# Nine tiles of a graph aggregation fetched row by row from SyncE instead of by GpSimd's gather

## The chip, the cores and the metric

The kernel runs on one core of a Trainium2 chip. The time is that of the whole program on the device, in microseconds (us), median of the runs shown. One execution was recorded by the hardware profiler.

## What is computed

Two graph layers over 6250 nodes with 256 features and 106,250 edges, sorted by destination; 6250 of the edges are self loops. All numbers are fp32.

```
# layer 0
msg_sum = segment_sum(x[src], dst)            # the first aggregation
deg     = segment_sum(1, dst)
x1 = layernorm(x + concat([x, msg_sum / max(deg, 1)]) @ W0.T + b0)
# layer 1: graph attention, 8 heads of 32
xp = x1 @ W;  a_src, a_dst, a_edge from xp, xp, edge_attr @ W_e
alpha = leaky_relu(a_src[src] + a_dst[dst] + a_edge)
attn  = softmax of alpha over the edges of each dst
y = layernorm(x1 + segment_sum(xp[src] * attn, dst) + bias) * gamma + beta
out = layernorm(x1 + y)
```

## The kernel before

The program has two stages, one after the other (a third, for lists of edges that are not as even as expected, is skipped when a flag says so). The change touches the first alone.

**Tiles.** The 100,000 edges without the self loops are cut into 782 tiles of 128 (`USED0`). For tile t, `src0[:, t // 128, t % 128]` holds, one per partition, the source nodes of its 128 edges. A gather fetches those 128 rows of x, 1 KB each, into a ring of 8 batches of 4 tiles in SBUF (`ring`, line 331). VectorE builds a 0/1 matrix that says which node of the current window each edge belongs to (`strips`, line 731, one instruction for 4 tiles). TensorE multiplies the two and adds into PSUM (line 566), one block of 128 nodes per bank; a tile whose window reaches over two blocks has two multiplications. The 257th column of the source is 1.0 and counts the degree. There are 49 blocks; each closes 16 tiles after the one before.

**The order of the work.** Every engine's program is unrolled by hand over the same slots, t = 0 to 795, one per tile. What is done for a block is placed some slots after the tile that closes it (`due(t, lag)`), and each engine waits on semaphores for what it needs.
- GpSimd (lines 321 to 334) only gathers: one indirect DMA per tile. Before the first tile of a batch it waits until TensorE has finished the batch that held the same part of the ring (`summed`), 32 tiles earlier.
- TensorE (from line 505) waits at the first tile of each batch for the four gathers (`gathered[r]`) and for the 0/1 matrices. In between it does the work of a block (transposes, products with the weights) and that of the edge features.
- SyncE (lines 395 to 425) issues, in slot order, the loads of edge features (line 379, one each 14 slots), the loads of x blocks (line 384), and the stores of four tables per block (lines 419, 420, 424, 425). Before each it waits for the engine that makes the data or frees the buffer. Edge features loaded in a slot are first used 25 slots later.
- VectorE prepares the lists of sources. The first chunk of 128 tiles is made at the start. The others come in three pairs of chunks from slot 18 on, ten slots a pair (`pair_step`, `pack`, `close_up`, `keep`, `unpack`): the edges of a tile lie in one partition of `packed`, source number and node number in one integer, and are then turned by TensorE into `src0`.

**Register loads.** In the second stage SyncE reads 16 integers at a time from SBUF into registers (`tile_bases`, line 128; the q-th such load starts at word 15q of `base_row`) and issues 16 DMAs whose DRAM address comes from one of these registers (line 981, 32 rows of 32 bytes each).

**Buffers.** Most tiles are carved from one large SBUF tensor, the arena, in order of the `carve` calls; `dprev` and `srcf` (7 x 128 words each) are used in slots 4 to 17 alone. In the built program `arena` begins at byte 69,024 of each partition and `base_row` at byte 27,264.

Of the kernel before, what the change touches and what calls it, by code (L numbers as in the profile page):

```python
# [5 lines left out]
P = 128  # L6
N, D, E, EDIM = 6250, 256, 106250, 64
HEADS = 8
C = D // HEADS
GROUP = 16  # L10
# [6 lines left out]
CHUNKS = 7  # L17
ROWS = CHUNKS * P
ACC = BLOCKS * P + P
XROW = D + HEADS  # L20
# [12 lines left out]
STRIPS = 12  # L33
# [3 lines left out]
i32 = mybir.dt.int32  # L37
ALU = mybir.AluOpType
ACT = mybir.ActivationFunctionType
AX = mybir.AxisListType  # L40
ENGINE = mybir.EngineType
# [24 lines left out]
USED0 = -(-EDGES0 // P)  # L66
# [8 lines left out]
NUMBER = 8192  # L75
# [10 lines left out]
def blocks_of0(j):  # L86

    return range(max(window_lo0(j), 0) // P, min(window_lo0(j) + REACH0 - 1, BLOCKS * P - 1) // P + 1)
# [12 lines left out]
def wait(engine, semaphore, value):  # L101

    if isinstance(value, int) and value <= 0:
        return
    engine.wait_ge(semaphore, value)
# [29 lines left out]
def gnn_kernel(nc, x, src, dst, edge_attr, w0, b0, w1, w_e, att_src, att_dst, att_edge, bias, gamma, beta, out):  # L135
    ctx = ExitStack()
    with ctx:
# [51 lines left out]
        BATCH = 4  # L189
# [45 lines left out]
        att_b = carve(3, D)  # L235
        prod = carve(3, D)

        SUM, CONST = PS[0:2], PS[2]
        TE, AE, TURN, YB, WB = PS[3:8]
        last_rows = N - (BLOCKS - 1) * P  # L240
# [15 lines left out]
        with ExitStack() as phase:  # L256
            def psem(name):
                return phase.enter_context(nc.semaphore(name))
# [3 lines left out]
            ends_blank, taken_loaded, rows_loaded, next_loaded = psem("ends_blank"), psem("taken_loaded"), psem("taken_rows_loaded"), psem("next_loaded")  # L262
            packed_ready, packed_turned, packed_read, indices_made = psem("packed_ready"), psem("packed_turned"), psem("packed_read"), psem("indices_made")
            placed = psem("edges_numbered")
            src_cast, windows_made, rel_made, jumps_made, cuts_made = psem("src_cast"), psem("windows_made"), psem("rel_made"), psem("jumps_made"), psem("cuts_made")
            prep_turned, prep_copied = psem("prep_turned"), psem("prep_copied")
            flagged, self_ready, weights_made = psem("jumps_summed"), psem("w_self_ready"), psem("weights_made")
# [24 lines left out]
            def pair_step(t):  # L292
                n, k = divmod(t - PAIR_FROM, PAIR_PACE)
                return (n, k) if 0 <= n < len(PAIRS) else (n, None)

            @block.gpsimd
            def _(pool):

                nc.gpsimd.iota(tile_no, [[P, CHUNKS]], base=0, channel_multiplier=1,
                               allow_small_or_imprecise_dtypes=True).then_inc(numbered, 1)  # L300
                nc.gpsimd.memset(taken_in[:, 0, 6, :], 0)
                nc.gpsimd.memset(taken_in[:, 1, 6, :], N)
                nc.gpsimd.memset(taken_in[0:1, 0, 0, 0:MARGIN], 0)
                nc.gpsimd.memset(taken_in[0:1, 1, 0, 0:MARGIN], -MARGIN).then_inc(ends_blank, 1)
                nc.gpsimd.memset(ints[:, 0, 6, :], 0)
                nc.gpsimd.memset(ints[:, 1, 6, :], N)
                nc.gpsimd.memset(ints[:, 2, 6, :], N)
                nc.gpsimd.memset(ints[0:1, 2, 0, 0:1], -1)
                nc.gpsimd.memset(next_in[:, CHUNKS - 1, :], N).then_inc(blank, 1)
                nc.gpsimd.memset(ident[:, :], 0.0).then_inc(made, 1)  # L310
                pool.wait_ge(made, 1)
                nc.gpsimd.affine_select(out=ident[:, :], in_=ident[:, :], compare_op=ALU.not_equal, fill=1.0,
                                        base=0, pattern=[[-1, P]], channel_multiplier=1).then_inc(made, 1)
                nc.gpsimd.iota(iota[:, :], [[1, P]], base=0, channel_multiplier=0,
                               allow_small_or_imprecise_dtypes=True)
                nc.gpsimd.memset(ones[:, :], 1.0)
                nc.gpsimd.memset(v_edge[:, :], 0.0)
                nc.gpsimd.memset(ring[:, :, :, D:XROW], 1.0).then_inc(made, 1)
                nc.gpsimd.iota(place, [[P * P, CHUNKS], [1, P]], base=0, channel_multiplier=P,
                               allow_small_or_imprecise_dtypes=True).then_inc(placed, 1)  # L320

                for t in range(USED0):
                    b, r = t // BATCH, t // BATCH % SLOTS0
                    if t == 0:
                        pool.wait_ge(indices_made, 1)
                    for n, (first, _) in enumerate(PAIRS):
                        if t == first * P:
                            pool.wait_ge(indices_made, n + 2)
                    if t % BATCH == 0:
                        wait(pool, summed, BATCH * (b - SLOTS0 + 1))  # L330
                    nc.gpsimd.indirect_dma_start(  # L331
                        out=ring[:, r, t % BATCH, 0:D], out_offset=None, in_=x[:, :],
                        in_offset=bass.IndirectOffsetOnAxis(ap=src0[:, t // P, t % P:t % P + 1], axis=0),
                    ).then_inc(gathered[r], 16)

            @block.sync
            def _(sp):
# [54 lines left out]
                    load_x(n)  # L392


                for t in range(USED0 + TAIL):
                    if t == 15:
                        sp.wait_ge(hot_ready, 1)
                        sp.dma_start(adst_dram[BLOCKS * P:ACC, :], strips[:, 0, 0:HEADS]).then_inc(zeros_out, 16)
                        sp.wait_ge(prep_copied, 8)
                        sp.dma_start(bases_dram[:, :], base_row[:, :]).then_inc(bases_stored, 16)  # L400
                    if t == PAIR_FROM:
                        sp.wait_ge(jumps_made, 1)
                        load_edges(0)
                        load_edges(1)
                    if t == PAIR_FROM + 3 * PAIR_PACE + CHUNKS:
                        sp.wait_ge(cuts_made, 1)
                        sp.dma_start(seg_dram.ap().rearrange("(c t) f -> t c f", c=CHUNKS), segment.rearrange("p c a e -> p c (a e)")).then_inc(cuts_stored, 16)
                    s, k = edge_step(t)
                    if k == RELOAD and s + 2 < GROUPS:
                        sp.wait_ge(te_ready, 2 * s + 2)  # L410
                        load_edges(s + 2)
                    c = due(t, DRAIN + 1)
                    if c is not None and c + 2 < BLOCKS:
                        sp.wait_ge(rdeg_made, c + 1)
                        load_x(c + 2)
                    c = due(t, TABLES + 1)
                    if c is not None:
                        sp.wait_ge(tables_made, c + 1)
                        sp.dma_start(x1_bias_dram[c * P:(c + 1) * P, :], x1_bias[:, c % 2, :]).then_inc(x1_stored[c % 2], 16)
                        sp.dma_start(x1_beta_dram[c * P:(c + 1) * P, :], x1_beta[:, c % 2, :]).then_inc(x1_stored[c % 2], 16)  # L420
                    c = due(t, COPY_WIDE + 1)
                    if c is not None:
                        sp.wait_ge(wide_copied, c + 1)
                        sp.dma_start(xp_dram[c * P:(c + 1) * P, :], x_wide[:, c % 2, 0:XROW]).then_inc(wide_stored[c % 2], 16)
                        sp.dma_start(adst_dram[c * P:(c + 1) * P, :], x_wide[:, c % 2, XROW:WIDE]).then_inc(wide_stored[c % 2], 16)
# [7 lines left out]
            def _(pe):  # L433
# [78 lines left out]
                for t in range(USED0 + TAIL):  # L512
# [41 lines left out]
                    if t < USED0:  # L554
                        if t == 0:
                            pe.wait_ge(made, 3)
                        b, r = t // BATCH, t // BATCH % SLOTS0
                        if t % BATCH == 0:
                            pe.wait_ge(gathered[r], 16 * (BATCH * (b // SLOTS0) + min(BATCH, USED0 - t)))
                            pe.wait_ge(hot_ready, b + 1)  # L560
                        for c in blocks_of0(t):
                            if t == OPENS0[c]:

                                wait(pe, staged_ready, c - 1)
                            at = strip_at0(t, c)
                            last = nc.tensor.matmul(SUM[c % 2][:, 0:D + 1], strips[:, t % STRIPS, at:at + P], ring[:, r, t % BATCH, 0:D + 1],  # L566
                                                    start=(t == OPENS0[c]), stop=(t == CLOSES0[c]))
                        last.then_inc(summed, 1)

# [76 lines left out]
            def _(dve):  # L646
# [32 lines left out]
                def keep(n):  # L679
                    nc.vector.tensor_copy(kept[:, 0:n, :], packed[:, 0:n, 0:P]).then_inc(packed_ready, 1)  # L680
# [148 lines left out]
                for t in range(USED0 + TAIL):  # L829
# [7 lines left out]
                        add_identity()  # L837
                    if t == 17:
                        make_flag()
                    n, k = pair_step(t)  # L840
                    if k == 0:
                        if n == 0:
# [3 lines left out]
                        close_up(2, k - 1)  # L846
                    if k == BITS:
                        keep(2)
                    if k == PAIR_PACE - 1:
                        unpack(n + 1, PAIRS[n][0], 2)  # L850
                    if PAIR_FROM + 3 * PAIR_PACE <= t < PAIR_FROM + 3 * PAIR_PACE + CHUNKS:
# [801 lines left out]
```

## Time and profile before

| | |
|---|---|
| median of 3 runs | 2133.14 us (2128.96 to 2136.32) |
| the profiled execution | 2129.82 us |
| its span, first to last instruction | 2128.3 us |
| mean granted clock of TensorE | 0.917 |
| busy: TensorE / VectorE / ScalarE / GpSimd | 82% / 48% / 23% / 72% |
| gathers of the first stage | 782, mean 951 ns |
| end of the first stage's sums | about 1019 us |

Busy time is time in an instruction; register work and the issue of DMAs are not counted in it, so SyncE has no share. "Granted clock" is the share of its full clock that TensorE was given. A row of a line's instructions gives their number, the minimum, median and maximum duration in ns, and the first and last start in us. "Idle until" counts the time that the engine stood still before such an instruction, by what ended it; "issue" is time in which it waited for nothing that the profile shows.

### The profile page before, as it was taken

How to read it: one execution, taken by the hardware profiler on the slowest of the kernel's cores; microseconds unless marked ns; L12 is line 12 of the kernel's file. 1: busy time of each engine (PE TensorE's matmuls, PEld its weight loads, DVE VectorE, ACT ScalarE, POOL GpSimd, SP SyncE). 2: the span in 40 equal slices, each digit the busy share in tenths (PEclk: the TensorE clock that was granted, in tenths of full speed). 3: DMA queues.
4: the chain of work that ended last, by engine and by line, in shares of the span. 5: the costliest groups of instructions: out<-in, count | busy, mean ns of one | idle time of the engine just before them, and what ended most of it. 6: DMA issues, size and time to landing. Idle time of an engine off the chain costs nothing.

```text
span 2128.3 us, 27303 instructions
## 1 busy us (share of the span) xinstructions
PE 1748.1 (82%) x8553; PEld 1453.7 (68%) x8553; DVE 1026.8 (48%) x2646; ACT 481.3 (23%) x929; POOL 1533.5 (72%) x1634
## 2 busy tenths in 40 slices
PE   2688999999999899899377887878888888887885
PEld 1577877878878777777266666666666766666664
DVE  5842222222222222222256667767666766667765
ACT  1122222222222222222112222222222222222221
POOL 4777777777777777777477777777777777777770
PEclk9899999999999999999678789999888978898987
DMA  5466666666666566654344555555555545555550
GB/s 130 134 178 163 168 165 165 162 160 163 166 163 170 158 166 161 163 161 138 99 128 132 142 137 141 138 131 145 141 137 141 138 132 143 140 139 137 142 128 24
DMA packets 300038, 307.04 MB, mean 144 GB/s; under 512 B 190763, under 2 KB 248019, under 8 KB 299892
## 3 DMA queue, kind: packets, MB, share of 16 engines
q0 software_dynamic: 77424, 214.93, 37.2%
q1 hardware_dynamic: 220754, 88.50, 16.0%
q10 hardware_dynamic: 1714, 1.84, 0.4%
q8 instruction: 71, 1.16, 0.2%
q14 instruction: 75, 0.61, 0.1%
HBM read 277.61 MB, written 27.45 MB: 143 GB/s over the span
## 4 chain that ended last, share of the span: by engine, by line
PE 27%; DVE 14%; POOL 4%; issue 4%; ACT 2%; DMA 0%; DVEq 0%; POOLq 0%
PE bank L1058 22%; POOL arena L963 4%; DVE arena L1112 3%; PE bank L1026 1%; PE bank L1019 1%; DVE arena L1100 1%; DVE bank L1198 1%; DVE arena L1204 1%; DVE arena L1202 1%; ACT L1072 1%; DVE arena L1226 1%; DVE arena L1224 1%; DVE bank L1221 1%; ACT bank L1080 1%; DVE arena L1148 0%
## 5 line engine op out<-in xcount | busy, mean ns | idle before, releaser
L963 POOL DMA_INDIRECT arena<-xp_dram,srcT x831 | 786.8, 947 | 274.0 <-issue 238.6
L331 POOL DMA_INDIRECT arena<-in_x,arena x782 | 743.3, 951 | 263.4 <-issue 218.7
L1058 PE MATMUL bank<-arena 128*128 128x264 f32 x2622 | 730.0, 431 | 37.4 <-DVE arena L1112 37.2
L566 PE MATMUL bank<-arena 128*128 128x257 f32 x2524 | 636.5, 387 | 20.8 <-DMA arena<-in_x,arena 20.7
L1058 PEld LDWEIGHTS bank<-arena 128*128 128x128 f32 x2622 | 535.0, 214 | 139.1 <-issue 45.5
L566 PEld LDWEIGHTS bank<-arena 128*128 128x128 f32 x2524 | 460.6, 192 | 84.6 <-DMA arena<-in_x,arena 19.9
L731 DVE TENSOR_TENSOR arena<-bank,arena 128x312 f32<-128x312 f32 x196 | 94.5, 483 | 579.4 <-PE bank L566 579.2
L1112 DVE TENSOR_TENSOR arena<-arena,bank 128x1280 f32<-128x1280 f32 x167 | 244.8, 1466 | 0.0
L509 PE MATMUL bank<-ident,arena 128*128 128x128 f32 x294 | 62.1, 293 | 74.1 <-ACT arena L634 39.2
L501 PEld LDWEIGHTS bank<-v_edge,arena 128*128 128x128 f32 x832 | 109.2, 192 | 5.5
L509 PEld LDWEIGHTS bank<-ident,arena 128*128 128x128 f32 x294 | 35.1, 146 | 108.4 <-ACT arena L622 51.2
L501 PE MATMUL bank<-v_edge,arena 128*128 128x16 f32 x832 | 99.9, 252 | 0.0
L1100 DVE TENSOR_TENSOR arena<-bank,relS 128x375 f32<-128x375 f32 x167 | 90.0, 540 | 16.8 <-PE bank L1058 16.4
L612 ACT COPY arena<-bank 128x512 f32<-128x512 f32 x104 | 60.2, 579 | 129.5 <-PE bank L488 129.5
L1019 PE MATMUL bank<-ident,arena 128*128 128x128 f32 x224 | 42.1, 320 | 51.3 <-DVE arena L1126 51.3
L1026 PEld LDWEIGHTS bank<-arena 128*128 128x128 f32 x448 | 62.4, 206 | 26.1 <-ACT arena L1068 19.1
L1068 ACT COPY arena<-bank 128x512 f32<-128x512 f32 x56 | 32.5, 581 | 201.2 <-PE bank L1019 187.9
L1019 PEld LDWEIGHTS bank<-ident,arena 128*128 128x128 f32 x224 | 31.5, 163 | 65.2 <-DVE arena L1126 60.3
L1026 PE MATMUL bank<-arena 128*128 128x32 f32 x448 | 60.6, 281 | 15.3 <-ACT arena L1068 11.8
L604 ACT COPY arena<-bank 128x256 f32<-128x256 f32 x147 | 54.7, 372 | 79.5 <-PE bank L509 78.3
L622 ACT ACTIVATE arena<-arena 128x256 f32<-128x256 f32 x49 | 24.9, 507 | 209.1 <-DVE arena L866 209.1
L1072 ACT ACT_TABLE_LOAD x55 | 70.6, 1283 | 1.0
(175 smaller groups left out, 1531.4 us busy)
## 6 DMA issues: line engine op xcount, KB each, us to landing
arena<-in_edge_attr SPq DMA_DIRECT2D x51, 512.0 KB, 4.9
arena<-adst_dram SPq DMA_DIRECT2D x896, 1.0 KB
arena<-xp_dram,srcT POOLq DMA_INDIRECT x831, 2.8
arena<-in_x,arena POOLq DMA_INDIRECT x782, 3.0
arena<-seg_dram SPq DMA_DIRECT2D x56, 192.0 KB
xp_dram<-arena SPq DMA_DIRECT2D x49, 132.0 KB
x_bias_dram<-arena SPq DMA_DIRECT2D x49, 128.0 KB, 2.5
x_beta_dram<-arena SPq DMA_DIRECT2D x49, 128.0 KB, 2.9
```

The source lines that it names most:

```text
L331: nc.gpsimd.indirect_dma_start(out=ring[:, r, t % BATCH, 0:D], out_offset=None, in_=x[:, :], in_offset=bass.IndirectOffsetOnAxis(ap=src0[: ...
L501: last = nc.tensor.matmul(AE[:, 16 * q:16 * (q + 1)], edgeT[:, half, P * j:P * (j + 1)], v_edge[:, :], start=True, stop=True)
L509: last = nc.tensor.transpose(TURN[:, P * k:P * (k + 1)], source[:, P * k:P * (k + 1)], ident[:, :])
L566: last = nc.tensor.matmul(SUM[c % 2][:, 0:D + 1], strips[:, t % STRIPS, at:at + P], ring[:, r, t % BATCH, 0:D + 1], start=(t == OPENS0[c]) ...
L731: nc.vector.tensor_tensor(strips[:, part, LEAD_IN:LEAD_IN + REACH0], CONST[:, P + D:P + D + REACH0].unsqueeze(1).to_broadcast([P, BATCH, R ...
L963: nc.gpsimd.indirect_dma_start(out=rows[:, t % HELD, :], out_offset=None, in_=xp_dram[:, :], in_offset=bass.IndirectOffsetOnAxis(ap=srcT[: ...
L1019: last = nc.tensor.transpose(TR[:, P * g:P * (g + 1)], hot[:, QUAD * g:QUAD * (g + 1), :].rearrange("p t w -> p (t w)"), ident[:, :])
L1026: last = nc.tensor.matmul(LOOK[:, QUAD * HEADS * g:QUAD * HEADS * (g + 1)], hotT[:, P * g:P * (g + 1)], windows[:, p, g, :], start=True, s ...
L1058: last = nc.tensor.matmul(SUM[c % 2][:, 0:XROW], strips1[:, t % SPAN_TILES, at:at + P], rows[:, t % HELD, :], start=(t == OPENS[c]), stop= ...
L1072: nc.scalar.activation(powers, below, ACT.Exp).then_inc(powers_ready, 1)
L1100: nc.vector.tensor_tensor(strips1[:, at:at + n, LEAD_IN:LEAD_IN + REACH], CONST[:, 0:REACH].unsqueeze(1).to_broadcast([P, n, REACH]), relS ...
L1112: nc.vector.tensor_tensor(v, v, w.unsqueeze(3).to_broadcast([P, n, HEADS, C]), ALU.mult).then_inc(weighted, 1)
```

## The change

Nine tiles (140, 212, 284, ..., 716: every 72nd) are no longer gathered by GpSimd. SyncE fetches them, one DMA for each of the 128 rows, from registers that it loads from a list in SBUF, 16 at a time. It begins 78 slots ahead of the tile and issues two rows per slot, so that the last go out 15 slots ahead. The rows land in two buffers in the space of `srcf`; their count column is set to 1.0 in slot 17. The list of sources is kept by edge along the row, in the space of `dprev`: for each pair of chunks VectorE takes the source number out of `packed` (two more operations on 128 x 256 integers). TensorE waits for all 128 rows before such a tile and reads them from there; the counts for `gathered` leave the nine out.

```diff
+        row_src = dprev.rearrange("p c e -> p (c e)").bitcast(i32).rearrange("p (c e) -> p c e", c=CHUNKS)
+        sent = srcf.rearrange("p c e -> p (c e)")[:, 0:2 * XROW].rearrange("p (a d) -> p a d", a=2)
+        SENT_FIRST, SENT_EVERY, SENT_LEAD, ROWS_A_SLOT = 140, 72, 78, 2
+        sent_tiles = list(range(SENT_FIRST, USED0, SENT_EVERY))
...
 (GpSimd)
                     if t % BATCH == 0:
                         wait(pool, summed, BATCH * (b - SLOTS0 + 1))
+                    if t in sent_tiles:
+                        continue
...
 (SyncE)
+                def send_rows(n, first):
+                    tile = sent_tiles[n]
+                    if first == 0:
+                        if n == 0:
+                            sp.wait_ge(rows_listed, 1 + len(PAIRS))
+                        if n >= 2:
+                            sp.wait_ge(summed, sent_tiles[n - 2] + 1)
+                    if first % GROUP == 0:
+                        _, values = nc.values_load_multi_w_load_instructions(
+                            row_src[tile % P:tile % P + 1, tile // P, first:first + GROUP], engines=(ENGINE.SP,), min_val=0, max_val=N - 1,
+                            skip_runtime_bounds_check_because="they are bounded to the last node")
+                        listed[:] = values
+                    for e in range(first, first + ROWS_A_SLOT):
+                        sp.dma_start(sent[e:e + 1, n % 2, 0:D], x[bass.ds(listed[e % GROUP], 1), :]).then_inc(rows_sent[n % 2], 16)
+
+                listed = []
                 for t in range(USED0 + TAIL):
+                    n = (t + SENT_LEAD - SENT_FIRST) // SENT_EVERY
+                    if 0 <= n < len(sent_tiles):
+                        first = ROWS_A_SLOT * (t + SENT_LEAD - sent_tiles[n])
+                        if first < P:
+                            send_rows(n, first)
...
 (TensorE)
                         if t % BATCH == 0:
-                            pe.wait_ge(gathered[r], 16 * (BATCH * (b // SLOTS0) + min(BATCH, USED0 - t)))
+                            pe.wait_ge(gathered[r], 16 * sum(pool_tiles(o) for o in range(r, b + 1, SLOTS0)))
                             pe.wait_ge(hot_ready, b + 1)
+                        source = ring[:, r, t % BATCH, 0:D + 1]
+                        if t in sent_tiles:
+                            n = sent_tiles.index(t)
+                            pe.wait_ge(rows_sent[n % 2], 16 * P * (n // 2 + 1))
+                            source = sent[:, n % 2, 0:D + 1]
...
 (VectorE)
+                        nc.vector.memset(sent[:, :, D:XROW], 1.0).then_inc(rows_listed, 1)
...
                     if k == BITS:
                         keep(2)
+                        first = PAIRS[n][0]
+                        listing = row_src[:, first:first + 2, :]
+                        order.did(nc.vector.tensor_scalar(listing, packed[:, :, 0:P], NUMBER - 1, None, ALU.bitwise_and))
+                        order.settle()
+                        nc.vector.tensor_scalar(listing, listing, float(N - 1), None, ALU.min).then_inc(rows_listed, 1)
```

## Rows read from the trace of the kernel before

**Rows 1.** The page, TensorE's granted clock in 40 slices of the span.
```profile
PEclk9899999999999999999678789999888978898987
```
**Rows 2.** Windows: stretch, its length, busy us of each engine, clock, DMA share, GB/s.
```profile
200.00:300.00 100.00, 93.71 (x511) 80.94 (x510) 25.42 (x79) 22.47 (x55) 75.62 (x81) 1.00 0.60 163
500.00:600.00 100.00, 93.19 (x507) 80.64 (x506) 24.89 (x77) 22.48 (x55) 75.63 (x81) 1.00 0.61 166
```
**Rows 3.** Line 331, GpSimd's gathers, and what ended the idle time before them.
```profile
L331 POOL DMA_INDIRECT arena<-in_x,arena x782: 942/946/1830, 29.9 to 1010.2; - x196
...
  issue: 218.7, 718
...
  PE bank L566: 19.2, 63
```
**Rows 4.** Line 566, TensorE's sums, from 200 to 500 and from 700 to 1020.
```profile
L566 PE MATMUL bank<-arena x805: 380/380/463, 199.7 to 499.9; 128*128 128x257 f32 x161
...
L566 PE MATMUL bank<-arena x818: 380/380/484, 700.2 to 1018.8; 128*128 128x257 f32 x164
...
  DMA arena<-in_x,arena: 23.8, 38
```
**Rows 5.** SyncE's timeline at the start: start us, us. Loads of one row each.
```profile
21.99 0.25 SPq L351 DMA_DIRECT2D arena<-in_dst  x1
22.29 0.25 SPq L351 DMA_DIRECT2D arena<-in_src  x1
```
**Rows 6.** Line 981, SyncE's DMAs with an address from a register.
```profile
L981 SPq FUSED_REGOPS  x896: 37/37/47, 1032.9 to 2074.8; - x180
L981 SPq MOVE arena<-adst_dram x896: 29/29/38, 1033.0 to 2074.8; - x180
L981 SPq DMA_DIRECT2D arena<-adst_dram x896: 315/316/1757, 1033.1 to 2074.9; - x180
```
**Rows 7.** SyncE's timeline, three of the six groups of sixteen from 1033 to 1130.
```profile
1033.07 7.88 SPq L981 DMA_DIRECT2D arena<-adst_dram  x16
...
1045.13 7.82 SPq L981 DMA_DIRECT2D arena<-adst_dram  x16
...
1120.87 8.85 SPq L981 DMA_DIRECT2D arena<-adst_dram  x16
```
**Rows 8.** Line 128, register loads: all 56, then those with q = 3, 4, 6.
```profile
L128 SPq TENSOR_LOAD <-base_row x56: 973/3497/3729, 1031.7 to 2058.7; - x56
...
L128 SPq TENSOR_LOAD <-base_row x1: 3280/3280/3280, 1073.8 to 1073.8; - x1
...
L128 SPq TENSOR_LOAD <-base_row x1: 978/978/978, 1092.0 to 1092.0; - x1
...
L128 SPq TENSOR_LOAD <-base_row x1: 3696/3696/3696, 1131.9 to 1131.9; - x1
```
**Rows 9.** SyncE's timeline from slot 56 on.
```profile
126.18 0.38 SPq L379 DMA_DIRECT2D arena<-in_edge_attr  x1
130.86 1.10 SPq L419 DMA_DIRECT2D x_bias_dram<-arena  x1
132.00 0.43 SPq L420 DMA_DIRECT2D x_beta_dram<-arena  x1
...
142.33 0.39 SPq L379 DMA_DIRECT2D arena<-in_edge_attr  x1
142.77 1.70 SPq L384 DMA_DIRECT2D arena<-in_x  x1
```
**Rows 10.** Time to landing: line 384, and the edge loads on the page.
```profile
DMA to landing us min/median/max: 2.1/2.6/6.1
...
arena<-in_edge_attr SPq DMA_DIRECT2D x51, 512.0 KB, 4.9
```
**Rows 11.** Windows, from the end of the first aggregation on.
```profile
1019.00:1087.00 68.00, 26.36 (x82) 19.73 (x82) 22.81 (x45) 5.78 (x12) 41.57 (x44) 0.53 0.41 111
```

More of the change, by code:

```diff
@@ L236, in gnn_kernel, with pool_tiles @@
         prod = carve(3, D)
+        row_src = dprev.rearrange("p c e -> p (c e)").bitcast(i32).rearrange("p (c e) -> p c e", c=CHUNKS)
+        sent = srcf.rearrange("p c e -> p (c e)")[:, 0:2 * XROW].rearrange("p (a d) -> p a d", a=2)
+        SENT_FIRST, SENT_EVERY, SENT_LEAD, ROWS_A_SLOT = 140, 72, 78, 2
+        sent_tiles = list(range(SENT_FIRST, USED0, SENT_EVERY))
+        def pool_tiles(b):
+            return sum(t not in sent_tiles for t in range(BATCH * b, min(BATCH * (b + 1), USED0)))
         SUM, CONST = PS[0:2], PS[2]
@@ L264, in gnn_kernel @@
             placed = psem("edges_numbered")
+            rows_listed, rows_sent = psem("rows_listed"), [psem(f"rows_sent{p}") for p in range(2)]
             src_cast, windows_made, rel_made, jumps_made, cuts_made = psem("src_cast"), psem("windows_made"), psem("rel_made"), psem("jumps_made"), psem("cuts_made")
@@ L565, in _ @@
                             at = strip_at0(t, c)
-                            last = nc.tensor.matmul(SUM[c % 2][:, 0:D + 1], strips[:, t % STRIPS, at:at + P], ring[:, r, t % BATCH, 0:D + 1],
+                            last = nc.tensor.matmul(SUM[c % 2][:, 0:D + 1], strips[:, t % STRIPS, at:at + P], source,
                                                     start=(t == OPENS0[c]), stop=(t == CLOSES0[c]))
```

## The prediction

> **What bounds the kernel now.** I read the page first, then the windows, then the instructions of single lines and what they waited for, and last SyncE's own timeline. The page's line of the granted clock splits the span [rows 1]: nearly all nines up to slice 19 of 40, then mixed digits. The first aggregation lies in the first 1019 us; the change touches nothing after it, so only the end of that stretch matters. In its windows GpSimd is busy 75.6 us of every 100 and TensorE 93 at a granted clock of 1.00, the 2.4 GHz level [rows 2], which names no bound. The groups do. GpSimd's gathers of x take 946 ns each with 0.30 us of issue before nearly every one, never a longer wait for TensorE, and the last starts at 1010.2 [rows 3]: one tile each 1.25 us, and 782 of them fill 30 to 1010. TensorE runs 805 records of the sums in 200 to 500, and 818 in 700 to 1018.8; the whole stage has 2524 records for 782 tiles, 3.23 each. So it takes 300 x 3.23 / 805 = 1.20 us a tile early, with no wait for a gather, and 318.6 x 3.23 / 818 = 1.26 us late, where it waits for gathers 38 times, 23.8 us [rows 4]. TensorE starts behind (the half clock of the start), catches up at 0.05 us a tile, and only from about tile 500 GpSimd holds it. The stage ends at 1019.2.
>
> **What is removed.** Nine gathers of 1.25 us: 11.25 us of GpSimd. TensorE at 1.20 us over the last 281 tiles, 337 us against the 353 it now takes, has 15 us to give, so all 11 would come back if nothing else changed: 1019.2 to 1008.
>
> **What is added, and where.** SyncE issues, in 64 of every 72 slots, two DMAs of one row with a register as source; every eighth slot (16 rows) loads 16 registers from SBUF. They stand in SyncE's program order before the waits and transfers of their slot: queued behind them are the x loads, the edge loads and the stores of the tables. A tile's last rows go out 15 slots before TensorE wants it, 15 x 1.25 = 19 us ahead. SyncE has 72 x 1.25 = 90.0 us a tile now.
>
> *One row.* Lone one-row DMAs of the start take 0.25 us each and follow at 0.30 [rows 5]. The nearest register-addressed ones are the window fetches of the second stage: 37 and 29 ns of register work and 316 ns of DMA for 32 rows [rows 6]. Sixteen run in 7.82 us at best: (7.82 - 0.316) / 15 = 0.500 us from one to the next, 0.184 beside the DMA [rows 7]. A one-row DMA with a register: 0.25 + 0.184 = 0.436 us. Some issues stick for about a microsecond; the six groups from 1033 to 1130 average 8.15 us, (8.15 - 7.86) / 16 = 0.02 a row. I take 0.456. Bounds: 0.42 (no sticking, shorter gaps), 0.52 (all as dear as the 32-row one). The shape decides for the low end: one row, one run.
>
> *One load of 16 registers.* The second stage has 56, from 0.97 to 3.7 us, median 3.5 [rows 8]. They are of two kinds. The q-th reads base_row from word 15q, byte 60q. q = 3 took 3.28 us, q = 6 took 3.70, q = 4 took 0.98; of all 56 the 14 with q a multiple of 4 took 0.97 to 1.43, the other 42 took 3.27 to 3.73. 60q is a multiple of 16 bytes just then (base_row begins on one). q = 2, 6, 10... begin 8 bytes past a 16-byte mark, and are long. The new loads read dprev, which is carved 28,038 words into the arena: 112,152 = 16 x 7009 + 8 bytes, the arena beginning on a multiple of 16. All offsets inside it (128 x chunk + 16 x step words) keep the 8. So every new load is of the long kind: 3.5 us, plus 0.08 to the next; bounds 1.0 (a row other than partition 0 or another cause makes them short) and 3.7.
> The Trainium skill, "Runtime: NRT & Kernel Launch", section "Instruction fetch mechanics", puts a register load at about 200 ns a register even in bulk, an estimate of 3.2 us for 16; the 42 long loads agree, the 14 short ones don't, and the trace decides.
>
> *What SyncE did already.* From 130.86 to 214.25 it has 29 issues, 15.4 us, and some 0.05 after each: 17 us; five of them stand in [rows 9], where two stuck (1.10 and 1.70 against 0.34). With medians alone it would be 12 a 72 slots. I take 15.
>
> *Sum for one tile of 72 slots:* 8 x 3.58 = 28.6; 128 x 0.456 = 58.4; together 87.0; others 15; 102 us against 90. SyncE is over-full by 12 us in each period. It does not wait any more once it is behind, so its own time sets the pace.
>
> *Sum for the stage.* SyncE stands at slot 62 after the edge load at 126.2 and the stores at 130.9 [rows 9]; I let its full work begin at 129. Nine tiles at 87.0 = 783; others 8 x 15 + 15 x 64/72 = 133; the last rows are issued at 129 + 783 + 133 = 1045, landed at about 1048 (x loads land 2.6 us after issue, [rows 10]). Then TensorE has tile 716 and 65 more at 1.20 = 79 us (GpSimd is 32 tiles ahead in the ring, and does the 34 others in 43), and a few us of half clock after the wait: where TensorE stood idle between the two aggregations its clock fell to 0.53 for 68 us [rows 11], here it has work at once, and I take 3. End: 1048 + 82 = 1130 against 1019.2, **+111 us**. In between the periods hide the rest: TensorE needs 72 x 1.20 = 86 plus the clock loss, under 102, so it idles 10 to 13 us before each sent tile from the second on. GpSimd's nine gathers saved are inside that idle time and bring nothing. VectorE's six short operations and a memset (0.3 us kind) end before SyncE needs them, by slot 46; nothing waits.
> The edge loads and stores come later by as much as SyncE lags, up to some 24 slots; edges are asked for 25 slots after their load and land in 4.9 us at the median [rows 10], so TensorE may stand at an edge tile instead of the sent one. That moves the wait, it does not add to it.
>
> The profiled execution took 2129.8 (span 2128.3), the median run 2133.1. Predicted: 2133 + 111 = 2244.
>
> **Rivals.**
> A. *SyncE keeps up; GpSimd's saving arrives.* It needs short loads (1.2 us): 8 x 1.28 + 58.4 + 15 = 84 us a tile, under 90, rows complete before each tile. For it: 14 of 56 loads were that short. Against: the 8-byte offset. Time: 1008, -11: 2122. The Trainium skill, "DMA: Bandwidth & Descriptors", section "Issuing engines are not separate DMA queues", says that another issuing engine only saves sequencer time, usually small beside the DMA. By it this rival would hold; the rows give 1 KB a 0.44 us issue on a queue with 1.25 us a slot for two, so here the sequencer's time is the case. It decides once a period passes 90 us.
> B. *As forecast, but a row costs what the 32-row fetch does* (0.52): 28.6 + 66.5 = 95.1 a tile, 9 x 8.1 = 73 more: 2317. For it: the only register-addressed row shown. Against: the one-row issues of 0.25.
> C. *Short loads and dear rows:* 10.2 + 66.5 + 15 = 92 a tile, just over 90: SyncE falls 10 us behind in the 64 busy slots and wins back 8, so the later tiles pass the 19 us by a few; that and the saving about cancel, 2125 to 2145.
>
> **Chances.** Forecast 0.64, B 0.21, A 0.11, C 0.04. Forecast's own range, loads 3.3 to 3.7, others 12 to 17: 2180 to 2290. The range 2175 to 2335 takes in B and leaves A and C out (0.15) and the ends of both. A change under 0.3% (6 us) can't be told from none here. Faster 0.11, same 0.03, slower 0.86.
>
> **What would show it.** In the changed profile: register loads at the new line of 3.3 to 3.7 us, 72 of them; one-row DMAs of 0.25 to 0.32 us, 1152 of them; SyncE's waits for TensorE and VectorE gone between 230 and 1040; TensorE waiting 10 us or more for the x rows of SyncE before most sent tiles; GpSimd waiting for TensorE (the ring full) just there; granted clock below 1.00 after these waits; first stage ending near 1130, the second as long as before. Short loads would make the forecast wrong and A right; rows at 0.50 make it B.

## The result

| | before | changed | ratio, 95% interval |
|---|---|---|---|
| median, us | 2131.85 (4 runs) | 2242.58 (4 runs) | 1.0523 (1.0492 to 1.0555) |

The change makes the kernel 111 us slower; 2244 was predicted. (The kernel before was timed again with every group of experiments, 2129.7 to 2132.2 us.) The profiled execution of the changed kernel took 2238.5, its span is 2237.0, 108.7 more than before.

The page of the changed kernel, TensorE's granted clock in 40 slices; in the first half two more slices read 8, where it was nearly all nines [rows 1]:

```profile
span 2237.0 us, 30828 instructions
...
PEclk9899999899989999999968988888889988888987
```

Windows (stretch, length, busy us and count of TensorE, its weight loads, VectorE, ScalarE, GpSimd, clock, DMA share, GB/s):

```profile
200.00:300.00 100.00, 90.12 (x456) 76.93 (x455) 23.88 (x74) 20.48 (x50) 75.60 (x81) 0.95 0.58 158
500.00:600.00 100.00, 84.85 (x450) 72.60 (x449) 21.07 (x65) 19.87 (x48) 66.38 (x71) 0.95 0.54 146
```

From 500 to 600 GpSimd issues 71 gathers instead of 81 and TensorE is busy 85 us instead of 93 [rows 2]. Both wait. For what, the lines tell: the gathers (343), TensorE's sums (605), and SyncE's new register loads (416) and one-row DMAs (421), each with minimum, median and maximum in ns:

```profile
L343 POOL DMA_INDIRECT arena<-in_x,arena x773: 940/946/1837, 29.6 to 1097.0; - x194
...
  PE bank L605: 122.2, 75
...
L605 PE MATMUL bank<-arena x2524: 378/381/797, 38.6 to 1129.9; 128*128 128x257 f32 x195
...
  DMA arena<-in_x: 85.3, 9
  DMA arena<-in_x,arena: 14.4, 6
...
L416 SPq TENSOR_LOAD <-arena x72: 3451/3730/4170, 132.2 to 1033.6; - x72
...
L421 SPq DMA_DIRECT2D arena<-in_x x1152: 224/228/1457, 136.6 to 1045.6; - x192
```

Read from the bottom: the last row is sent at 1045.6; TensorE waits nine times for rows of x from SyncE, 85.3 us; GpSimd, whose gathers are as fast as before [rows 3], waits 122 us for TensorE to free the ring; the stage ends at 1130 instead of 1019 [rows 4]. The second stage is as long as before (2237.0 - 1130 = 1107; 2128.3 - 1019 = 1109).

SyncE's own waits (who waited for whom: us in total, times, longest), between 235 us and the end of the sums; first before, up to 1000 us:

```profile
SPq L384 <- DVE arena L866: 226.1, 33, 8.7
SPq L419 <- DVE arena L891: 172.8, 39, 6.6
SPq L379 <- PE bank L488: 155.9, 42, 8.1
SPq L424 <- ACT arena L643: 79.1, 39, 3.4
```

and then in the changed kernel, up to 1040 us:

```profile
SPq L416 <- PE bank L605: 16.9, 7, 3.7
SPq L391 <- PE bank L522: 0.5, 2, 0.3
```

Of some 640 us of waiting nearly nothing is left. Even the 16.9 us are no waiting: between 231.0 (last row of the first sent tile) and 1045.6 no two SyncE instructions lie more than 0.4 us apart. SyncE has become the engine that sets the pace: 814.6 us for eight tiles, 101.8 each, where 72 slots of GpSimd's pace are 90.

### The profile page after: what moved, and what is told of

The parts are those of the page before. It is cut to its first block and busy times, and to the rows that moved or that the text cites. A ratio compares the mean times of both kernels' runs of the same rounds, so it can differ in the third digit from the quotient of the medians.

```text
span 2237.0 us, 30828 instructions
## 1 busy us (share of the span) xinstructions
PE 1770.4 (79%) x8553; PEld 1474.0 (66%) x8553; DVE 1029.0 (46%) x2653; ACT 481.2 (22%) x929; POOL 1524.2 (68%) x1625
## 5 line engine op out<-in xcount | busy, mean ns | idle before, releaser
L343 POOL DMA_INDIRECT arena<-in_x,arena x773 | 733.8, 949 | 359.8 <-issue 212.4
L605 PE MATMUL bank<-arena 128*128 128x257 f32 x2524 | 649.6, 394 | 97.1 <-DMA arena<-in_x 85.3
L1103 PEld LDWEIGHTS bank<-arena 128*128 128x128 f32 x2622 | 535.5, 214 | 138.4 <-issue 45.4
L605 PEld LDWEIGHTS bank<-arena 128*128 128x128 f32 x2524 | 473.0, 197 | 158.5 <-issue 98.8
L543 PE MATMUL bank<-ident,arena 128*128 128x128 f32 x294 | 63.7, 300 | 79.2 <-ACT arena L673 41.3
L1064 PE MATMUL bank<-ident,arena 128*128 128x128 f32 x224 | 41.5, 317 | 50.4 <-DVE arena L1171 50.4
L1071 PEld LDWEIGHTS bank<-arena 128*128 128x128 f32 x448 | 62.2, 206 | 27.0 <-ACT arena L1113 19.2
L643 ACT COPY arena<-bank 128x256 f32<-128x256 f32 x147 | 54.7, 372 | 86.4 <-PE bank L543 85.3
L522 PE MATMUL bank<-ident,arena 128*128 128x128 f32 x416 | 64.3, 278 | 9.9 <-DMA arena<-in_edge_attr 7.8
```

What stands on the lines that cost most here:

```text
L343: nc.gpsimd.indirect_dma_start(out=ring[:, r, t % BATCH, 0:D], out_offset=None, in_=x[:, :], in_offset=bass.IndirectOffsetOnAxis(ap=src0[: ...
L522: last = nc.tensor.transpose(TE[:, P * j:P * (j + 1)], edge_in[:, s % 2, P * (4 * half + j):P * (4 * half + j + 1)], ident[:, :])
L543: last = nc.tensor.transpose(TURN[:, P * k:P * (k + 1)], source[:, P * k:P * (k + 1)], ident[:, :])
L1064: last = nc.tensor.transpose(TR[:, P * g:P * (g + 1)], hot[:, QUAD * g:QUAD * (g + 1), :].rearrange("p t w -> p (t w)"), ident[:, :])
L1071: last = nc.tensor.matmul(LOOK[:, QUAD * HEADS * g:QUAD * HEADS * (g + 1)], hotT[:, P * g:P * (g + 1)], windows[:, p, g, :], start=True, s ...
L1103: last = nc.tensor.matmul(SUM[c % 2][:, 0:XROW], strips1[:, t % SPAN_TILES, at:at + P], rows[:, t % HELD, :], start=(t == OPENS[c]), stop= ...
```

## The experiments

The theory: in a period (the 72 slots from one sent tile to the next) SyncE's queue has more work than time, and the 30 us of long register loads tip it. Whatever stands in the queue then comes late. All edits are to the changed kernel. Ratios are against the kernel before, timed beside them.

**The list aligned.**

```diff
+        spare = carve(2)
         dprev = carve(CHUNKS, P)
```

> Two unused words are carved ahead of dprev, so that the list of rows begins on a multiple of 16 bytes instead of 8 past one; nothing else differs. Theory (SyncE is over-full, and 72 long register loads of 3.76 us, 30 us of its 101.5 us a period, make it so): the loads take 1.0 to 1.4 us, the period needs 8 x 1.3 + 128 x 0.44 + 13.6 = 80 us, under 90, no wait for rows, and GpSimd's nine saved gathers arrive: 2132 - 11 = 2121 (2116 to 2127). Rival (place in the row has nothing to do with it; loads are long for the first aggregation's traffic): loads stay at 3.7 us and the time at 2242. Rival (loads short, but one-row DMAs still hold SyncE over 90 us): 2135 to 2160.

2120.57 us, ratio 0.995 (0.9932 to 0.9968): 122 us faster than the changed kernel, by two unused words, and faster than the one before. The register loads and the sums:

```profile
L417 SPq TENSOR_LOAD <-arena x72: 1203/1322/1718, 129.7 to 897.7; - x72
...
L606 PE MATMUL bank<-arena x2524: 379/380/798, 38.0 to 1005.9; 128*128 128x257 f32 x195
```

The two words move everything that is carved behind them by 8 bytes too, the buffers of the rows among it. But the one-row DMAs are the same (228 ns), and the second stage is too (2114.4 - 1006.3 = 1108 us). SyncE has 34 us of idle time again between 209 and 908, so a period's work is some 83 us, and TensorE never waits for it. The stage ends at 1006 instead of 1019: the 11 us that GpSimd saves, and a little.

**The same list moved by 16 bytes.** `carve(4)` instead of `carve(2)`.

> Four unused words ahead of dprev instead of two: the list moves by 16 bytes and still begins 8 past a multiple of 16. Theory (only the place against 16 bytes counts): the loads stay at 3.4 to 4.2 us, 2242. Rival (the old place alone was bad, for another reason than its place against 16 bytes): loads near 1.3 us and 2121.

2239.21 us, ratio 1.0511 (1.0478 to 1.0544; two runs), and the loads stay long:

```profile
L417 SPq TENSOR_LOAD <-arena x72: 3452/3741/4087, 130.3 to 1030.5; - x72
```

So the loads are not short because the list left its old place: 16 bytes further they are long, 8 bytes further short.

**No register loads.**

```diff
-                    if first % GROUP == 0:
-                        _, values = nc.values_load_multi_w_load_instructions(
...
-                        sp.dma_start(sent[e:e + 1, n % 2, 0:D], x[bass.ds(listed[e % GROUP], 1), :]).then_inc(rows_sent[n % 2], 16)
+                        sp.dma_start(sent[e:e + 1, n % 2, 0:D], x[P * n + e:P * n + e + 1, :]).then_inc(rows_sent[n % 2], 16)
```

> The register loads are left out and the 1152 one-row DMAs fetch fixed rows of x (so nine tiles get other sources than the reference's): the number, size and place of the DMAs stay. Theory: 128 x 0.30 to 0.35 + 13.6 = 55 us a period, SyncE keeps up: 2121 (2116 to 2127). Rival (the one-row DMAs themselves, their landing or the DMA engines' load, hold the tiles up): TensorE still waits for them, 2150 or more.

2118.70 us, ratio 0.9933 (0.9913 to 0.9953), with all 1152 DMAs in place:

```profile
L416 SPq DMA_DIRECT2D arena<-in_x x1152: 223/252/1980, 131.6 to 907.7; - x192
```

GpSimd's saving arrives whole, so the small transfers and their landing cost nothing that shows. The edit also takes the register work from each row; that the loads alone tip the queue is shown by the aligned list.

**The loads kept, a quarter of the rows.** GpSimd gathers all tiles and TensorE reads them; SyncE waits only for its own earlier rows.

> All 72 long loads of 16 registers stay, of the 1152 one-row DMAs only 288 are sent (4 of 16), GpSimd gathers all 782 tiles and TensorE reads them from the ring. Theory (no part costs by itself, only a sum over 90 us a period): 30 + 32 x 0.45 + 13 + gaps = 60 us, 2132 (2127 to 2137). Rival (a long load harms by itself, for instance by holding back the edge loads and stores behind it): 2140 or more.

2130.41 us, ratio 1.0006 (0.9993 to 1.0019). All 72 loads are there and long, and cost nothing either:

```profile
L414 SPq TENSOR_LOAD <-arena x72: 3450/3748/4124, 132.2 to 905.7; - x72
```

The loads without any row:

> The 72 long register loads stay in SyncE, the one-row DMAs are left out and GpSimd gathers all 782 tiles. Theory (neither part costs by itself, only their sum passes 90 us a period): SyncE needs 30 + 12 us a period, nothing waits, 2132 (2127 to 2137). Rival (a long load harms by itself, by what it does to SBUF or to the transfers behind it): 2140 or more.

It gave 2132.19 us, ratio 1.001 (0.9995 to 1.0026), but says nothing on the loads: nobody read the registers any more, and the built program had no such load. What it does show is that VectorE's list making and memset cost nothing.

**GpSimd gathers the nine too.** The `continue` is taken out and the counts for `gathered` are those of before.

> GpSimd gathers the nine tiles too, into their places in the ring, where nobody reads them; TensorE still waits for and reads SyncE's rows. Theory (GpSimd's saving lies inside the time in which the ring is full): the time of the changed kernel, 2242 (2236 to 2248). Rival (the saving of 9 x 1.25 us is paid out in the changed kernel): 2253.

2240.18 us, ratio 1.0502 (1.0475 to 1.0528). 11 us more of GpSimd's work change nothing: with SyncE as the bound the saving lies inside waiting.

**Nobody waits for the rows.** GpSimd gathers all tiles and TensorE reads them from the ring, with the counts for `gathered` of before; all loads and rows stay in SyncE.

```diff
-                    if t in sent_tiles:
-                        continue
...
-                            pe.wait_ge(rows_sent[n % 2], 16 * P * (n // 2 + 1))
-                            source = sent[:, n % 2, 0:D + 1]
...
-                            sp.wait_ge(summed, sent_tiles[n - 2] + 1)
+                            sp.wait_ge(rows_sent[n % 2], 16 * P * (n // 2))
```

> SyncE loads and sends as in the changed kernel, but GpSimd gathers all 782 tiles and TensorE reads all of them from the ring: nobody waits for SyncE's rows (before it fills a buffer again SyncE waits for its own earlier rows). Theory (SyncE is one queue in program order; it is over-full, and whatever stands in it comes late): the wait moves to the next thing in the queue that TensorE needs, the edge features, used 25 slots after their load and landed some 4 slots after it, so 21 slots of lag are allowed where the rows allow 15. At 1043 us SyncE stands at slot 701 as before and TensorE may stand at about 722: 1043 + 60 x 1.20 + 3 = 1118 against 1130: about 2230 (2220 to 2240), with TensorE waiting for the edge loads. Rival (only TensorE's wait for the sent rows costs): 2132.

2235.67 us, ratio 1.0491 (1.0461 to 1.0521). The wait named by the first profile is gone, and 7 us of 111 with it. TensorE's waits for DMAs now:

```profile
PE bank L542 <- DMA arena<-in_x: 50.2, 14, 7.8
...
PE bank L521 <- DMA arena<-in_edge_attr: 30.8, 11, 4.8
...
PE bank L600 <- DMA arena<-in_x,arena: 10.5, 3, 9.8
```

Lines 542 and 521 transpose x blocks and edge features. The edges that I expected are the smaller part; the larger are the x blocks, used 24 slots after their load.

**A longer lead.** `SENT_LEAD` 94 instead of 78.

> SyncE begins 94 slots ahead instead of 78, everything else as in the changed kernel: the last rows of a tile are due 31 slots ahead instead of 15. Theory (throughput: SyncE has more work in a period than time, so a longer lead is spent once): all comes earlier by the 16 slots by which the first send begins earlier, at most 18 us: 2242 - 18 = 2224 (2218 to 2236). Rival (latency: each tile's burst of 95 us is just too long for its lead, 16 slots more cover the 10 to 13 us of each wait): no waits, 2121.

2239.33 us, ratio 1.051 (1.0488 to 1.0532). The rival falls: a period is still 101.9 us (last rows from 216.7 to 1032.1 for eight tiles), so it is throughput and not latency. But the theory's range is missed too: 3 us were gained, within the spread of the runs, and not 18. The last row does come 13.6 us earlier; TensorE then waits for x blocks (45.3 us) and edges (38.3), as with the rows unused. I had left out what the rest of the queue allows: x blocks 24 slots of lag and edges 25, less some 2 and 4 slots for landing, and not the 31 that the rows now had.

**Fewer tiles.** Every 84th.

> Every 84th tile instead of every 72nd is sent (8 tiles); the loads stay long. Theory (throughput of SyncE): 84 slots give 105 us, SyncE needs 87.5 + 13.6 x 84 / 72 = 103.4 us, so it just keeps up over a period, though it is some 20 us late within the 64 busy slots: rows of the last sent tile at about 231 + 7 x 103.4 = 955, end of the stage at 955 + 2 + 54 x 1.20 + 3 = 1025: 2137 (2128 to 2146). Rival (a fixed price for each sent tile, 111 / 9 = 12.3 us): 8 x 12.3 = 99, 2231.

2166.04 us, ratio 1.0144 (1.011 to 1.0177). Neither came out: the fixed price would have given 2231, and 34 us instead of 111 for one tile less speaks for a capacity, but I had 5. The four runs lie from 2157 to 2177, and the profiled one is the longest. Its trace gives 108.1 us a period, over the 105 of 84 slots, where I had 103.4: SyncE's other issues took 17.9 us a period instead of 15.9, and the rest 90.2 (1.3 of it idle) instead of 87.5. SyncE's timeline in the 20 slots without rows (start, us):

```profile
444.30 0.41 SPq L391 DMA_DIRECT2D arena<-in_edge_attr  x1
444.75 2.18 SPq L396 DMA_DIRECT2D arena<-in_x  x1
446.97 0.43 SPq L453 DMA_DIRECT2D x_bias_dram<-arena  x1
...
448.95 0.43 SPq L391 DMA_DIRECT2D arena<-in_edge_attr  x1
449.43 2.28 SPq L396 DMA_DIRECT2D arena<-in_x  x1
```

SyncE catches up here, everything back to back, and the issue that stands right behind an edge load takes 2 us instead of 0.34. That this is the whole of the missing 2 us a period is my reading; no run took it out.

**Aligned, and eleven tiles.**

> The aligned list, with every 64th tile sent (11 tiles instead of 9), so that SyncE sends in every slot. SyncE needs per 64 slots 8 x 1.39 + 0.1 and 128 x 0.45 + 11 = 80.4 us, the slots give 80.0 by GpSimd's pace less the tile saved, 78.7. Theory: 78.7 to 80.4, a lag of 1.7 us a period, within the 19 us of lead until the last tiles: GpSimd saves 13.75 us, of which TensorE's own pace (1.20 us a tile, at least 1004 for the end of the stage against 1006 with nine) leaves 1 or 2 more: 2119 (2114 to 2126), not to be told from the nine aligned tiles. Rival (two more tiles bring their 2.5 us and nothing else): 2118. Rival (SyncE over-full again): 2128 or more.

2139.71 us, ratio 1.0045 (1.0034 to 1.0057). The rival holds: over-full again. The loads are short (median 1291 ns), but eleven tiles follow at 81.0 us each (210.8 to 1021.1 for ten), without one gap over 0.4 us. TensorE in its early pace asks for 64 slots in 77 us, GpSimd's pace allows 78.7. A lag of 2 to 4 us a period, ten times, passes the 19 us of lead before the end, and TensorE waits for rows of SyncE again, five times:

```profile
L606 PE MATMUL bank<-arena x2524: 380/380/795, 38.6 to 1029.4; 128*128 128x257 f32 x195
...
  DMA arena<-in_x: 12.0, 5
```

My own sum had 80.4 against 78.7 and should have said so: 1.7 x 10 = 17 us is no margin against 19, and the measured 81.0 makes it 23.

## Where the prediction was right and where not, point by point

- *GpSimd's saving would all arrive if nothing else changed.* Shown by the aligned list: 2121 to 2122 expected, 2120.6 measured.
- *Register loads long, by the 8 bytes.* 72 loads of 3.45 to 4.17 us, median 3.73 where I took 3.5: 30.3 us a tile instead of 28.6. The aligned list and its 16-byte twin show that the place counts. The long loads passed the upper bound of 3.7 of [rows 8].
- *One row 0.436 us, 0.456 with sticking.* The DMA takes 228 ns, not 250, outside the band that I gave for it; from one row to the next the median is 0.410, under my lower bound of 0.42, and with those that stick the mean is 0.452: 57.8 us a tile instead of 58.4.
- *Others 15.* 12.4 us in instructions and 1.3 between them, 13.7. So the loads were put 1.7 us too low, rows and others 0.6 and 1.3 too high, and the errors cancel.
- *102 us a period.* 101.8. *Last row sent at 1045.* 1045.6. *End at 1130.* 1130. The closeness is partly luck: besides the three terms, full work began at 132, not 129, and the first tile took 99 us where the sum has 100.
- *TensorE waits from the second sent tile on, 10 to 13 us.* There were nine waits: 3.5 us at the first tile, then 7.4 to 12.9, and under 10 at each of the last four.
- *The clock.* Around each wait the granted clock was 0.5, the 1.2 GHz level, for 10 to 17 us; at eight of the nine it had fallen before the wait was over, and 3 to 12 us of it lay behind the wait's end. In the windows above it was 0.95 instead of 1.00. For the last wait I had put down a loss of 3 us; 4.0 us at half clock lay behind it, which can have cost 2 at most. In the periods the loss lies inside TensorE's waiting.
- *TensorE may stand at an edge tile instead.* In the changed kernel it did so little: 7.8 us for edges and 4.3 for x blocks. Where nobody waits for the rows it did, but longer for x blocks (50.2 us) than for edges (30.8): the step named the smaller of the two.
- *A sticking share per row.* Wrong in kind: most issues that stick stand right behind an edge load (below). For nine tiles the sum was the same, for eight it was not.
- *Rivals.* A's condition (short loads) was not met here; where the aligned list met it, A's time of 2122 came out (2120.6). B is out by the row of 0.41 us. C was not run as such, as its rows are dear; with eleven aligned tiles the near-tie came out at +10 us.

## What to carry to other kernels

Sum a queue's work per period before giving it more, with the register loads, and compare it with the slowest engine's pace; where it was over, a longer lead and dropping the wait that the profile names brought 3 and 7 us of 111, since everything in that queue comes late. Put lists that a sequencer loads into registers on multiples of 16 bytes. A saving on the bounding engine is worth something only while the engine that takes the work over has the time.

## What the runs showed of the hardware

- Sixteen registers from SBUF by one SyncE load: 1.20 to 1.72 us where the words begin on a multiple of 16 bytes, 3.45 to 4.17 where they begin 8 past one, 72 loads each. In [rows 8] the same with 4, 8 and 12 past. The Trainium skill ("Runtime: NRT & Kernel Launch", "Instruction fetch mechanics") has about 200 ns a register even in bulk; the long loads are near it (233 ns), the aligned ones take 83 ns. The page speaks of the runtime's own loads, and the rows here are loads from SBUF.
- A one-row DMA of 1 KB holds SyncE for 228 ns with its address from a register, 252 ns (median) without: the fixed rows follow at 0.295 us, the others at 0.410. The register work between the DMAs seems to shorten them; that was not tested.
- The DMA issued right behind a 512 KB edge load (16 runs of 256 bytes for each of 128 partitions) sticks: its issue takes much longer than its median. In the kernel before, from 126 to 1019 us, all 18 issued within 1 us of the end of such an issue took 0.9 to 2.9 us, and of the 259 others 7 took over 0.7; in the changed kernel, from 130 to 1130, 44 of 45 took over 0.7, against 6 of 1383. SyncE's timeline of the kernel before:

```profile
413.83 0.39 SPq L379 DMA_DIRECT2D arena<-in_edge_attr  x1
414.26 1.78 SPq L384 DMA_DIRECT2D arena<-in_x  x1
```

The second issue takes 1.78 us where 0.34 is its median. That the edge load's many runs keep the issue path busy is an inference; no run took it apart.
